# Leaky rectifier in one ScalarE pass and first normalisation on GpSimd, in the attention stage

**Trace summary.** How to read it: one execution, slowest core, us unless ns; L and a number is a source line. 1 busy time by engine, 2 the same in 40 slices (tenths; PEclk the granted TensorE clock), 3 DMA queues, 4 the chain that set the end, 5 groups by cost and what they waited for, 6 DMA issues and landing times. The chain is left out here.

```text
span 729.4 us, 13886 instructions; the slowest of 8 cores (721.2 to 729.4 us)
## 1 busy us (share of the span) xinstructions
PE 631.5 (87%) x3959; PEld 543.3 (74%) x3959; DVE 595.5 (82%) x1642; ACT 460.1 (63%) x944; POOL 457.8 (63%) x561
## 2 busy tenths in 40 slices
PE   3678898898978678999999999999996979996885
PEld 3457797888977567888888888888895467895563
DVE  5588989999976667899999999999975676724995
ACT  0268656665863577888888888888872223314662
POOL 3356656674763227888888888888898362401543
PEclk9989879998978679999999999999999789998996
DMA  7720000000000000000000000000000000000000
GB/s 187 190 61 2 1 2 1 1 1 1 2 1 1 8 19 9 10 11 10 11 10 11 10 10 11 10 11 10 10 9 1 0 1 0 2 0 1 1 1 29
DMA packets 21291, 12.25 MB, mean 17 GB/s; under 512 B 5048, under 2 KB 19360, under 8 KB 21216
## 3 DMA queue, kind: packets, MB, share of 16 engines
q1 hardware_dynamic: 19584, 11.10, 6.0%
q10 hardware_dynamic: 1632, 0.27, 0.2%
HBM read 8.47 MB, written 0.79 MB: 13 GB/s over the span
## 5 line engine op out<-in xcount | busy, mean ns | idle before, releaser
L395 POOL TENSOR_TENSOR gat_masked<-gat_masked,gat_leaky 128x512 f32<-128x512 f32 x64 | 81.2, 1270 | 70.9 <-ACT gat_leaky L673 70.6
L1254 DVE SCALAR_TENSOR_TENSOR mb_conv<-mb_b_proj,conv_w,mb_conv 128x511 f32<-128x511 f32 (+1 forms) x141 | 104.2, 743 | 6.5 <-ACT mb_conv L1047 3.9
L600 PE MATMUL gat_b_o<-gat_wh,gat_probs_t 128*128 128x128 f32 x512 | 77.7, 300 | 3.6 <-DVE gat_probs_t L465 1.8
L600 PEld LDWEIGHTS gat_b_o<-gat_wh,gat_probs_t 128*128 128x128 f32 x512 | 70.5, 213 | 6.1 <-ACT gat_probs_t L688 3.3
L1206 POOL TENSOR_TENSOR mb_y_gated<-mb_y,mb_z 128x256 f32<-128x256 f32 x64 | 51.7, 808 | 33.5 <-DVE mb_y L1304 33.5
L941 PEld LDWEIGHTS mb_b_y<-mb_xdt,mb_seg_exp 128*128 128x128 f32 x512 | 67.3, 192 | 3.4
L941 PE MATMUL mb_b_y<-mb_xdt,mb_seg_exp 128*128 128x64 f32 x512 | 64.0, 268 | 0.0
L1266 DVE TENSOR_TENSOR mb_seg_exp<-mb_seg_exp,mb_xh 128x512 f32<-128x512 f32 x64 | 55.8, 872 | 5.1 <-ACT mb_seg_exp L1080 5.1
L1187 POOL TENSOR_TENSOR mb_xdt<-mb_xh,dt 128x256 f32<-128x256 f32 x64 | 40.5, 633 | 22.2 <-ACT mb_xh L1092 16.6
L673 ACT ACTIVATE gat_leaky<-gat_masked,gat_wh 128x512 f32<-128x512 f32 x64 | 45.5, 716 | 6.5 <-DVE gat_top L442 6.5
L1080 ACT ACTIVATE mb_seg_exp<-mb_b_seg 128x512 f32<-128x512 f32 x64 | 38.3, 599 | 16.6 <-PE mb_b_seg L906 15.9
(11 more groups left out here) (334 smaller groups left out, 2023.7 us busy)
## 6 DMA issues: line engine op xcount, KB each, us to landing
X<-in_x SPq DMA_DIRECT2D x16, 256.0 KB, 6.2
mb_ct<-mb_xbc SPq DMA_DIRECT2D x16, 128.0 KB, 2.2
seg_rows_in<-cum_rows SPq DMA_DIRECT2D x128, 2.0 KB
adj<-in_adj SPq DMA_DIRECT2D x4, 256.0 KB, 4.8
w<-in_L_ffn_W SPq DMA_DIRECT2D x2, 512.0 KB
seg_rows_in<-cum_rows SPq DMA_DIRECT2D x64, 4.0 KB
w<-in_L_ffn_Wo SPq DMA_DIRECT2D x1, 512.0 KB
out<-ex_out SPq DMA_DIRECT2D x2, 256.0 KB, 2.3
```

What stands on the lines that cost most here:

```text
L395: pool.tensor_tensor(z, z, V[:, t, :], ALU.add).then_inc(S("scored"), 1)
L600: mm = pe.matmul(b_o[u][:, t * P:(t + 1) * P], PT[t % 2][:, s, :], WH[b % RING][:, s, 0:128], start=(s == 0), stop=(s == T - 1))
L1254: op = dve.scalar_tensor_tensor(out=dst, in0=bank_of(b, k)[:, 0:N - back], scalar=m.CW[:, g, 3 - back:4 - back], in1=dst, op0=ALU.mult, op ...
```

**Starting point.**

| what | before |
|---|---|
| time, median of 3 | 731.88 us (730.93 to 732.35) |
| profiled execution | 731.19 us, span 729.4 us on its slowest core |
| spans of the 8 cores | 721.2 to 729.4 us |
| granted TensorE clock of the cores | 0.923 to 0.941 |
| busy: TensorE, VectorE, ScalarE, GpSimd | 87%, 82%, 63%, 63% of the span |
| attention stage | about 26 to 240 us of the span |

**Task.**

```python
x = x + _L0_gnn_ref(_layernorm(x, axis=-1), adj, W, a)

def _L0_gnn_ref(h, adj_matrix, W, a):
    Wh = jnp.einsum('bnf,fo->bno', h, W)
    s1, s2 = Wh @ a1, Wh @ a2
    e = s1[:, :, None] + s2[:, None, :]
    e = jnp.where(e >= 0, e, 0.2 * e)
    e = jnp.where(adj_matrix[None] == 0, -jnp.inf, e)
    attention = jax.nn.softmax(e, axis=-1)
    return jnp.einsum('bij,bjo->bio', attention, Wh)
```

**Modification.** ScalarE's pass becomes a parametric rectifier: it adds the row score and gives values below zero the slope 0.2, so its output is the whole leaky rectifier and the exponential reads it directly. GpSimd's addition of the two parts is gone, and with it one column of the extended weight (130 columns become 129) and the factor 0.2 in the column score. The bias of the exponential takes two small VectorE instructions where it took three. The first normalisation goes from VectorE to GpSimd, as an addition of the negated mean and a multiplication; the negated mean is made on GpSimd once per batch. The masked tile comes free when the rectifier has read it, and the rectified tile when the exponential has.

```diff
@@ setup, gpsimd
                     pool.tensor_tensor(m.RSTD[:, at], m.RSTD[:, at], m.MHALF[:, at], ALU.pow)
+                    pool.tensor_scalar(m.NMEAN[:, at], m.MV[:, at, 0], -1.0, None, ALU.mult)
@@ setup, vector
-                dve.tensor_scalar(m.WEXT[:, 129:130], b_small[:, 0:1], 1.0 - LEAK, None, ALU.mult)
-                dve.tensor_scalar(m.WA2B[:, :], b_small[:, 1:2].broadcast_to([P, P]), LEAK, None, ALU.mult)
+                dve.tensor_copy(m.WA2B[:, :], b_small[:, 1:2].broadcast_to([P, P]))
@@ attention, gpsimd
                     pool.tensor_tensor(m.RSTD[:, at], m.RSTD[:, at], m.MHALF[:, 0:T], ALU.pow).then_inc(S("x_rstd"), 1)
-
-                def score(b, t):
-                    z = ZM[b % 2][:, t, :]
-                    pool.wait_ge(S("leaky_made"), b * T + t + 1)
-                    pool.tensor_tensor(z, z, V[:, t, :], ALU.add).then_inc(S("scored"), 1)
+                    pool.tensor_scalar(m.NMEAN[:, at], m.MV[:, at, 0], -1.0, None, ALU.mult).then_inc(S("x_rstd"), 1)
+
+                def norm(b):
+                    wait(pool, S("h_turned"), b - 1)
+                    wait(pool, S("x_rstd"), 2 * (b - m.FIRST + 1))
+                    for t in range(T):
+                        q = b * T + t
+                        pool.tensor_scalar(H[b % 2][:, t, :], m.X[:, q * P:(q + 1) * P], m.NMEAN[:, q:q + 1],
+                                           m.RSTD[:, q:q + 1], ALU.add, ALU.mult).then_inc(S("h_ready"), 1)
...
-                for b in range(2):
-                    for t in range(T):
-                        score(b, t)
+                for b in range(5):
+                    norm(b)
                 for b in range(B + 2):
                     if 2 <= b:
                         make_rstd(pool, m, S("stats1_kept"), b - 2).then_inc(S("rstd1"), 1)
-                    if b + 2 < B:
-                        score(b + 2, 0)
-                        score(b + 2, 1)
-                        score(b + 2, 2)
+                    if 1 <= b and b + 4 < B:
+                        norm(b + 4)
+                    if m.FIRST <= b + 5 < B:
+                        x_rstd(b + 5)
                     if 2 <= b:
                         add_bias(b - 2)
-                    if b + 2 < B:
-                        score(b + 2, 3)
-                    if m.FIRST <= b + 5 < B:
-                        x_rstd(b + 5)
@@ attention, vector
-                def norm(b):
-                    u = b % 2
-                    wait(dve, S("h_turned"), b - 1)
-                    wait(dve, S("x_rstd"), b - m.FIRST + 1)
-                    for t in range(T):
-                        q = b * T + t
-                        dve.tensor_scalar(H[u][:, t, :], m.X[:, q * P:(q + 1) * P], m.MV[:, q:q + 1, 0],
-                                          m.RSTD[:, q:q + 1], ALU.subtract, ALU.mult).then_inc(S("h_ready"), 1)
...
                     for t in ts:
-                        wait(dve, S("exped"), (b - 2) * T + t + 1)
+                        wait(dve, S("leaky_made"), (b - 2) * T + t + 1)
...
-                    dve.scalar_tensor_tensor(out=bias, in0=s1, scalar=LEAK, in1=low, op0=ALU.mult, op1=ALU.add)\
+                    dve.wait_ge(S("tops"), 2 * b + 1)
+                    dve.scalar_tensor_tensor(out=bias, in0=c, scalar=LEAK, in1=c, op0=ALU.mult, op1=ALU.min)\
                        .then_inc(S("tops"), 1)
...
-                norm(0)
-                norm(1)
                 for b in range(2):
                     mask(b, range(T))
                     keep_wh(b)
                     tops(b)
-                    norm(b + 2)
-                norm(4)
...
-                    if 1 <= b and b + 4 < B:
-                        norm(b + 4)
@@ attention, scalar
-                    wait(act, S("scored"), (b - 1) * T + t + 1)
-                    act.activation(V[:, t, :], ZM[u][:, t, :], ACT.Relu, bias=WH[b % RING][:, t, 129:130], scale=(1 - LEAK) / LEAK)\
+                    wait(act, S("exped"), (b - 1) * T + t + 1)
+                    act.activation(V[:, t, :], ZM[u][:, t, :], ACT.Prelu, bias=WH[b % RING][:, t, 128:129], alpha=LEAK)\
                        .then_inc(S("leaky_made"), 1)
...
-                    act.wait_ge(S("scored"), b * T + t + 1)
+                    act.wait_ge(S("leaky_made"), b * T + t + 1)
...
-                    act.activation(PS[u][:, t, :], ZM[u][:, t, :], ACT.Exp, bias=BIAS[u][:, 2, t:t + 1],
+                    act.activation(PS[u][:, t, :], V[:, t, :], ACT.Exp, bias=BIAS[u][:, 1, t:t + 1],
...
                 for t in range(T):
+                    exp(0, t)
                     leaky(1, t)
-                    exp(0, t)
```

More of the change, by code:

```diff
@@ L344, in attention @@
         HTS = [mem.sb(f"gat_ht{u}", P, N) for u in range(2)]
-        WH = [mem.sb(f"gat_wh{k}", P, T, 130) for k in range(RING)]
+        WH = [mem.sb(f"gat_wh{k}", P, T, 129) for k in range(RING)]
         ZM = [mem.sb(f"gat_masked{u}", P, T, N) for u in range(2)]
@@ L350, in attention @@
         TOP = [mem.sb(f"gat_top{u}", P, T) for u in range(2)]
-        BIAS = [mem.sb(f"gat_exp_bias{u}", P, 3, T) for u in range(2)]
+        BIAS = [mem.sb(f"gat_exp_bias{u}", P, 2, T) for u in range(2)]
         SUM = [mem.sb(f"gat_sum{k}", P, T) for k in range(RING)]
@@ L433, in keep_wh @@
                     wait(dve, S("mixed"), (b - RING + 1) * T)
-                    dve.tensor_copy(WH[b % RING][:, 0:2, :], b_wh[0][:, 0:260].rearrange("p (t n) -> p t n", t=2))\
+                    dve.tensor_copy(WH[b % RING][:, 0:2, :], b_wh[0][:, 0:260].rearrange("p (t n) -> p t n", t=2)[:, :, 0:129])\
                        .then_inc(S("wh_ready0"), 1)
@@ L451, in tops @@
                     wait(dve, S("exped"), (b - 1) * T)
-                    s1, c, low, bias = WH[b % RING][:, :, 128], *(BIAS[u][:, k, :] for k in range(3))
-                    dve.scalar_tensor_tensor(out=c, in0=TOP[u][:, :], scalar=-1.0 / LEAK, in1=s1,
+                    s1, c, bias = WH[b % RING][:, :, 128], BIAS[u][:, 0, :], BIAS[u][:, 1, :]
+                    dve.scalar_tensor_tensor(out=c, in0=TOP[u][:, :], scalar=-1.0, in1=s1,
                                              op0=ALU.mult, op1=ALU.subtract).then_inc(S("tops"), 1)
[L455 to L458, removed]
-                    dve.scalar_tensor_tensor(out=bias, in0=s1, scalar=LEAK, in1=low, op0=ALU.mult, op1=ALU.add)\
+                    dve.wait_ge(S("tops"), 2 * b + 1)
+                    dve.scalar_tensor_tensor(out=bias, in0=c, scalar=LEAK, in1=c, op0=ALU.mult, op1=ALU.min)\
                        .then_inc(S("tops"), 1)
@@ L582, in project @@
                         at = 130 * (t % 2)
-                        mm = pe.matmul(b_wh[t // 2][:, at:at + 130], HTS[u][:, t * P:(t + 1) * P], m.WEXT[:, :],
+                        mm = pe.matmul(b_wh[t // 2][:, at:at + 129], HTS[u][:, t * P:(t + 1) * P], m.WEXT[:, :],
                                        start=True, stop=True)
@@ L677, in exp @@
                     u = b % 2
-                    act.wait_ge(S("scored"), b * T + t + 1)
-                    act.wait_ge(S("tops"), 3 * b + 3)
+                    act.wait_ge(S("leaky_made"), b * T + t + 1)
+                    act.wait_ge(S("tops"), 2 * b + 2)
                     wait(act, S("recip"), b - RING + 1)
                     wait(act, S("probs_turned"), (b - 2) * T + t + 1)
-                    act.activation(PS[u][:, t, :], ZM[u][:, t, :], ACT.Exp, bias=BIAS[u][:, 2, t:t + 1],
+                    act.activation(PS[u][:, t, :], V[:, t, :], ACT.Exp, bias=BIAS[u][:, 1, t:t + 1],
                                    accum_out=SUM[b % RING][:, t:t + 1]).then_inc(S("exped"), 1)
@@ L692, in keep_wh @@
                     wait(act, S("mixed"), (b - RING + 1) * T)
-                    act.activation(WH[b % RING][:, 2:4, :], b_wh[1][:, 0:260].rearrange("p (t n) -> p t n", t=2), ACT.Copy)\
+                    act.activation(WH[b % RING][:, 2:4, :], b_wh[1][:, 0:260].rearrange("p (t n) -> p t n", t=2)[:, :, 0:129], ACT.Copy)\
                        .then_inc(S("wh_ready1"), 1)
@@ L2087, in build @@
         m.RSTD = sb("rstd", P, Q)
+        m.NMEAN = sb("minus_mean", P, Q)
         m.IDENT = sb("ident", P, P)
@@ L2133, in build @@
                 m.NEGM = sb("neg_mask", P, T, N)
-                m.WEXT = sb("gat_w_ext", P, 130)
+                m.WEXT = sb("gat_w_ext", P, 129)
                 m.WA2B = sb("gat_wa2_wide", P, P)
```

**After the run.** Run time went down by 3.7%.

The changed kernel takes 704.56 us against 731.54 us: a ratio of 0.963 (95% interval 0.961 to 0.965), 27 us faster. The forecast was 719 us, so the gain is twice the 13 us that were counted.

The account below looks back on a forecast made before the run. The prediction took VectorE to pace the attention stage, with TensorE's floor of 11.45 us a batch right behind it. Gains of 8 + 5 - 2 + 2 = 13 us gave 719 us, range 709 to 729.

Parts of the forecast that it names:

- the 13 us that were counted: Whole kernel: predicted gain, 8 + 5 - 2 + 2 us from attention loop, its start, a slower first normalisation and TensorE's clock.
- VectorE paces the stage: Attention stage, 100 to 200 us: VectorE, busy 93.8 us of 100, sets the pace; TensorE, at 91.6, stands right behind.
- Moving the normalisation takes 36.1 us off VectorE: Attention stage: moving the first normalisation to GpSimd relieves VectorE by 36.1 us, 2.25 us a batch.
- The additions that go are a load of 81.2 us on GpSimd, an engine with room: Attention stage: 64 additions of 1.27 us leave GpSimd, 81.2 us of load on an engine with room.
- GpSimd's normalisation costs at most 1.22 us: Attention stage: each of 64 moved normalisations costs at most its later-stage twin's 1.22 us, about 78 us; no added GpSimd load.
- TensorE's floor stays at 11.45 us a batch, so at most 1 us comes back per batch: Attention loop: VectorE's floor falls to about 9.4 us, TensorE's stays 11.45, so at most 1 us of 12.5 returns.
- One ScalarE pass of the same cost, no table load: Attention stage: ScalarE's pass before the exponential costs what the rectifier did; 128 table loads would give over 800 us.
- The start gains 5 us less 2: Attention start: without four VectorE normalisations (5.08 us) the loop begins about 5 us sooner, less 2 for a slower first normalisation.
- The sum 8 + 5 - 2 + 2: the loop, the start, the slower first normalisation, TensorE's clock: Whole kernel: these four terms, from the attention stage, add up to a predicted gain of 13 us.
- the 8: Attention loop: predicted gain of 8 us, counted as 0.6 us a batch over some 14 batches.
- the 2: TensorE: predicted gain of 2 us from its clock, a little higher as its pauses shrink.

**Why the prediction was right in direction and half the size.**

**The main cause.** The 64 additions of 128x512 on GpSimd held up VectorE's instructions on its way to the second normalisation of each batch (the bias of the exponential, statistics of a later batch, then that normalisation), and TensorE waits for it: on core 3 for 10.7 us, in seven waits, before the change, and for 1.6 us after. Taking the additions away, with the one-pass rectifier that makes them needless, brought the whole measured gain: with the first normalisation put back on VectorE and the additions gone, the kernel took 704.4 us, the changed one 704.56. With the normalisation moved and the additions kept, it took 729.3, against about 732 before.

That it is the hold-up, more than the addition as a step before the exponential, is shown by the place of one small step on GpSimd, which waits for VectorE's statistics and stood behind the additions or ahead of them. With 64 additions whose result nobody reads, the changed kernel took 705.6 us when GpSimd ran them after VectorE's way to the second normalisation, and 720.0 us when it ran them beside it; TensorE's waits for that normalisation rose from 2.5 to 2.8 us on the eight cores to between 8.8 and 9.0. With the real additions, the same move of place made 729.3 into 712.6 us, and the waits of 16.5 to 19.1 us fell to between 5.5 and 6.8.

**The clock.** TensorE's granted clock fell behind such waits: on core 3 of the kernel before, after a wait of 1.72 us that ended at 87 us, it was 0.50 of full from 90 to 96 us, that is 1.2 GHz. With most of the waits gone, TensorE was busy 8.1 to 15.2 us less in the loop on the eight cores, with the same matmul instructions, and idle 10.1 to 12.4 us less. But the clock came with the waits and was not a cause by itself: with products that nobody reads put ahead of those waits, two cores of the kernel before had the full clock over the whole loop, and it lasted 176 us there, against about 158 in the changed kernel; those products kept TensorE busy for 22.6 us in all, and it still stood idle for 11.8.

Point by point:

- *VectorE paces the stage.* Its way to the second normalisation did, its total load did not. With the normalisation taken off it alone, VectorE was busy 81 to 90 of 100 us on the eight cores, where it had been 92 to 99, and the time fell by 0.4%. The forecast had read the pace from a busy share of 94%, which contained the time that instructions stood waiting for GpSimd.
- *Moving the normalisation takes 36.1 us off VectorE.* It was the term that was to bring the gain of the loop. This step failed. Of the 36.1 us, 14.6 were hold-up: without the additions the same instructions on VectorE took 21.5 us, 399 ns each for 625. The move itself brought nothing measurable once the additions were gone.
- *The additions that go are a load of 81.2 us on GpSimd, an engine with room.* This was the costliest omission. Their price stood in VectorE's rows: the first bias instruction, on 128x4 numbers, had a mean of 609 ns before and 182 after (core 3, whole span). So it did at the start, where the forecast saw four normalisations take 5.08 us beside four additions and booked it to the start alone; the median of all 64 was 339 ns each.

```profile
L453 DVE SCALAR_TENSOR_TENSOR gat_exp_bias<-gat_top,gat_wh 128x4 f32<-128x4 f32 x16 | 9.7, 609 | 0.9 <-ACT gat_wh L693 0.7
L443 DVE SCALAR_TENSOR_TENSOR gat_exp_bias<-gat_top,gat_wh 128x4 f32<-128x4 f32 x16 | 2.9, 182 | 1.9 <-ACT gat_wh L674 1.9
```

- *GpSimd's normalisation costs at most 1.22 us.* The bound held; it took 0.45 us, and GpSimd came out 49.6 us lighter.
- *TensorE's floor stays at 11.45 us a batch, so at most 1 us comes back per batch.* This step failed too, and it is the bound that kept the forecast small. The loop now runs 158.5 us for 16 batches, 9.9 us each, where the same count gives 11.5 before. The busy time behind the 11.45 held slow stretches: from 72 to 100 us the granted clock was 0.76 before, a mean of stretches at 2.4 and at 1.2 GHz that came after pauses in which TensorE stood for VectorE. After, it was 1.00, and 147 matmul instructions became 225.
- *One ScalarE pass of the same cost, no table load.* Right: 716 ns before and after, and no load of a table within the stage.
- *The start gains 5 us less 2.* Right within about a microsecond: the loop began 4.1 us sooner, for 3.
- *The sum 8 + 5 - 2 + 2: the loop, the start, the slower first normalisation, TensorE's clock.* Its last term was the most mis-sized. The loop gave 20.1 to 25.3 us on the eight cores where 8 + 2 were counted: 10.1 to 12.4 of them were TensorE's idle time, for the 8, and 8.1 to 15.2 its shorter busy time at the higher clock, for the 2. That the 8 came near was luck: it was derived from a lighter VectorE, and the move that makes it lighter brought nothing.

The Trainium skill bears on the main cause, on its page "SBUF — State Buffer", section "Who interferes with whom": VectorE and GpSimd share a pair of ports, held for a whole instruction, and "Issue order, not op shape, decides who blocks." The traces agree: the bias instruction of 0.15 us that began 0.08 us into an addition of 1.27 us lasted 1.21 us. The same section says that a VectorE instruction with two inputs in SBUF contends with a GpSimd instruction that reads SBUF, and one with a single input, outside a two-port mode, does not. The bias instructions (two such inputs) were held, and the statistics (one) took 0.86 us for four beside additions or not. The normalisations, with one tensor as input, were held as well, up to 1.43 us for 0.33; no run here shows in which mode they ran.

What stays open: the place of the additions was worth 14 to 17 us of the 27, in two kernels that lie between the one before and the changed one. The rest is left to the other hold-ups, the third bias instruction, the step between rectifier and exponential and the earlier start, and was not divided among them.

**What to carry to other kernels.**

A small VectorE instruction whose mean is several times its least duration (609 ns for 155 here) can be a sign that a long GpSimd instruction runs beside it. Then look at which wait ends behind it before counting GpSimd's load as free, and try first to move the long instruction to another place in GpSimd's order: here its place was worth 14 to 17 us of 27. Busy shares of engines that hold each other up or run at a low clock were no floors here. For VectorE the shortest duration times the count came nearer to one: 64 first normalisations of 0.325 us make 20.8, and they took 21.5 once the additions were gone. For TensorE it does not serve, as its instructions overlap: 180 of 275 ns kept it busy for 22.6 us.

**What the runs showed that was not expected.**

The same 128x128 normalisation with two scalars per row took GpSimd 440 to 479 ns as an addition and multiplication in the attention stage, and 793 to 3,876 ns as a subtraction and multiplication in a later stage; the two differ in operation and in what ran beside them, and which of the two matters was not tried. A kernel can carry most of the old load and be fast: with 64 additions that nobody reads put on GpSimd in the better place, VectorE and GpSimd were busy 44.2 and 40.6 us from 100 to 150 us, and the kernel took 705.6 us; in the kernel before they were busy 46.6 and 33.1 us, and it took about 732.
